# A graph network's first edge stage: a new order of work on every engine, one-hots on VectorE, the second layer's positive part on ScalarE

## The diff under test

The lists of all engines get new lags and a new order, and the deepest lag goes from 12 to 10. All four one-hots of a step are made by one VectorE operation (before, two of them were made by GpSimd). The positive part after the second layer norm goes from VectorE to ScalarE. Two of TensorE's waits go (on onehot_ready and on sq2_done), and the direction of a step is read by load_row instead of value_load.

```diff
         def direction(eng, s):
-            return eng.value_load(dir_s[0:1, bass.ds(s.n(), 1)], min_val=0, max_val=1)
+            return load_row(eng, dir_s[0:1, bass.ds(s.n(), 1)], 1, 1)[0]
...
                         engine.wait_ge(compared, s.n(1, LOT - WINDOW))
-                        engine.wait_ge(onehot_ready, s.n(1, LOT - WINDOW))
                         engine.wait_ge(ea1_turned, s.n(1, LOT - WINDOW))
...
-            def compare(s):
-
-                if s.trip is not None or s.at >= RING:
-                    engine.wait_ge(summed, s.n(1, 1 - RING))
-                for j in range(2):
-                    last = nc.gpsimd.tensor_scalar(onehot[:, s.slot(RING), j, :], iota_f[:, :],
-                                                   rec[:, s.slot(WINDOW), j, R_LOC0:R_LOC0 + 1], None, ALU.is_equal)
-                last.then_inc(onehot_ready, 1)
-
-            pipeline(pool, STEPS, WINDOW, [(0, gather), (8, compare)])
+            pipeline(pool, STEPS, WINDOW, [(0, gather)])
...
                     engine.wait_ge(scaled2, s.n(1, -1))
-                    engine.wait_ge(sq2_done, s.n(T, -T))
...
             def node_sum(s):
                 r, h = s.slot(RING), s.slot(2)
-                engine.wait_ge(h2_ready, s.n(1, 1))
-                engine.wait_ge(onehot_ready, s.n(1, 1))
                 engine.wait_ge(compared, s.n(1, 1))
                 if s.trip is not None or s.at >= 1:
                     engine.wait_ge(added, s.n(T))
+                engine.wait_ge(h2_ready, s.n(1, 1))
...
-            pipeline(pe, STEPS, WINDOW, [(4, turn_ea), (9, second_product), (11, node_sum), (7, turn_v),
-                                         (4, first_product)])
+            pipeline(pe, STEPS, WINDOW, [(4, first_product), (3, turn_ea), (6, turn_v), (7, second_product),
+                                         (9, node_sum)])
...
-            pipeline(act, STEPS, WINDOW, [(4, scale_span), (8, relu1), (10, squares2), (10, deviation2), (4, copy_ea),
-                                          (5, squares1), (6, deviation1)])
+            def relu2(s):
+                rows2 = h2[:, s.slot(2), :, :].rearrange("p t f -> p (t f)")
+                engine.wait_ge(shifted2, s.n(1, 1))
+                A.activation(rows2, rows2, ACT.Relu).then_inc(h2_ready, 1)
+
+            pipeline(act, STEPS, WINDOW, [(3, copy_ea), (9, relu2), (6, relu1), (2, scale_span), (4, squares1),
+                                          (7, squares2), (4, deviation1), (7, deviation2)])
...
-                V.tensor_tensor(onehot[:, s.slot(RING), 2:T, :], iota_f[:, :].unsqueeze(1).to_broadcast([P, T - 2, P]),
-                                rec[:, s.slot(WINDOW), 2:T, R_LOC0:R_LOC0 + 1].to_broadcast([P, T - 2, P]),
+                V.tensor_tensor(onehot[:, s.slot(RING), :, :], iota_f[:, :].unsqueeze(1).to_broadcast([P, T, P]),
+                                rec[:, s.slot(WINDOW), :, R_LOC0:R_LOC0 + 1].to_broadcast([P, T, P]),
                                 ALU.is_equal).then_inc(compared, 1)
...
-            def relu2(s):
-                engine.wait_ge(shifted2, s.n(1, 1))
-                V.tensor_scalar(h2[:, s.slot(2), :, :], h2[:, s.slot(2), :, :], 0.0, None, ALU.max).then_inc(h2_ready, 1)
-
...
-            pipeline(dve, STEPS, WINDOW, [(11, invert2), (3, turn_span), (11, norm2), (6, variance1), (5, floor_span),
-                                          (12, add0), (11, shift2), (12, add1), (5, join), (12, add2), (7, invert1),
-                                          (8, compare), (12, add3), (11, relu2), (7, norm1), (4, clear)])
+            pipeline(dve, STEPS, WINDOW, [(10, add0), (4, floor_span), (5, variance1), (10, add1), (4, clear), (10, add2),
+                                          (4, join), (2, turn_span), (5, invert1), (10, add3), (8, invert2), (5, norm1),
+                                          (8, norm2), (8, compare), (8, shift2)])
```

More of the change, by code:

```diff
@@ L1028, in phase_first_edges @@
         offset, turned_span, scales_ready, floors_ready = sem("e_offset"), sem("e_turned_span"), sem("e_scales_ready"), sem("e_floors_ready")
-        onehot_ready, compared = sem("e_onehot_ready"), sem("e_compared")
+        compared = sem("e_compared")
         ea1_turned, ea1t_ready, v_in_psum = sem("e_ea1_turned"), sem("e_ea1t_ready"), sem("e_v_in_psum")
```

## The program it belongs to

```python
logits = leaky_relu(concat([xn[col], xn[row]]) @ w_att + b_att, 0.01)
flow_in = concat([xn[col], edge_attr])              # 128 + 64 values an edge
def direction(mask, w1, b1, g1, be1, w2, b2, g2, be2):
    attn = masked_softmax(logits, mask[:, None])    # over all edges
    h = attn * flow_in
    h = relu(ln(h @ w1 + b1) * g1 + be1)            # 192 -> 256
    h = relu(ln(h @ w2 + b2) * g2 + be2)            # 256 -> 128
    h = where(mask[:, None], h, 0.0)
    return segment_sum(h, row, num_segments=n)
flow_d2t = direction(row < col, ...)
flow_t2d = direction(row > col, ...)
upd = relu(ln(concat([flow_t2d, flow_d2t]) @ node_w + node_b) * node_g + node_be)
...
```

## The kernel as it stood

| | |
|---|---|
| time, median of 3 runs | 5510.21 us (5500.13 to 5532.28) |
| span of the profiled execution | 5503.0 us |
| TensorE matmuls, share of the span | 76% |
| VectorE / ScalarE / GpSimd, share of the span | 76% / 57% / 71% |
| in 1400 to 2900 us, inside the first edge stage: TensorE / VectorE / ScalarE / GpSimd busy | 1343.86 / 1188.33 / 1063.01 / 1061.94 us of 1500 |
| granted TensorE clock there, share of full speed | 0.97 |

### Profiler output for the unedited kernel

How to read it: one execution, slowest core, us unless ns; L and a number is a source line. 1 busy time by engine, 2 the same in 40 slices (tenths; PEclk the granted TensorE clock), 3 DMA queues, 4 the chain that set the end, 5 groups by cost and what they waited for, 6 DMA issues and landing times. The chain is left out here.

```text
span 5503.0 us, 115391 instructions
## 1 busy us (share of the span) xinstructions
PE 4174.0 (76%) x23535; PEld 2778.4 (50%) x23536; DVE 4176.1 (76%) x9357; ACT 3146.0 (57%) x12311; POOL 3892.4 (71%) x3918
## 2 busy tenths in 40 slices
PE   1454444446988888888889877777777779989998
PEld 1333333335877777777778642323323235555554
DVE  6677777775877777777778667777777678888888
ACT  3111111114777777677767566666666567778777
POOL 2777777776867777667767247777777757777777
PEclk9777777777999999999999569999999988899888
DMA  8343333333323333333335123333333530000000
GB/s 308 120 121 110 115 117 112 120 101 88 106 87 92 88 89 91 88 89 88 92 88 79 33 91 104 108 107 107 108 103 108 107 26 5 4 5 5 4 4 5
DMA packets 272743, 471.01 MB, mean 86 GB/s; under 512 B 94695, under 2 KB 177754, under 8 KB 272298
## 3 DMA queue, kind: packets, MB, share of 16 engines
q0 software_dynamic: 115840, 243.64, 17.1%
q1 hardware_dynamic: 144454, 187.72, 11.5%
q10 hardware_dynamic: 12004, 34.83, 1.6%
HBM read 373.68 MB, written 92.28 MB: 85 GB/s over the span
## 5 line engine op out<-in xcount | busy, mean ns | idle before, releaser
L1075 POOL DMA_INDIRECT e_u<-u_table,e_rec x928 | 960.1, 1035 | 486.3 <-DVE e_v L1263 243.5
L1746 PE MATMUL m_p_q<-m_q,m_onehot 128*128 128x512 f32 x1856 | 905.7, 636 | 311.1 <-DVE mix_sum L1791 268.8
L1684 POOL DMA_INDIRECT m_q<-x_table,m_rec x928 | 896.9, 966 | 297.7 <-issue 272.0
L716 POOL DMA_INDIRECT records<-b_stage,b_islot x832 | 858.0, 1031 | 315.4 <-issue 207.0
L1746 PEld LDWEIGHTS m_p_q<-m_q,m_onehot 128*128 128x128 f32 x1856 | 358.3, 202 | 857.5 <-issue 855.7
L2051 ACT ACTIVATE f_prod<-f_p_u,f_agg 128x64 f32<-128x64 f32 x3136 | 681.1, 378 | 177.7 <-PE f_p_u L1964 163.3
L1791 DVE TENSOR_TENSOR mix_sum<-mix_sum,m_p_q 128x512 f32 x928 | 635.2, 685 | 174.2 <-DVE mix_sum L1791 112.5
L739 ACT COPY b_stage<-b_features 128x256 f32<-128x256 f32 x208 | 84.2, 405 | 961.4 <-DMA records<-b_stage,b_islot 909.4
L1214 ACT ACTIVATE e_h_t<-e_p_turn,gb 128x512 f32<-128x512 f32 x464 | 335.4, 773 | 400.5 <-PE e_p_turn L1121 400.5
L1700 ACT ACTIVATE m_q<-m_q,m_rec 128x160 f32<-128x160 f32 x928 | 320.9, 416 | 368.8 <-DMA m_q<-x_table,m_rec 368.1
L1964 PE MATMUL f_p_u<-f_w,f_x_t 64*128 64x512 f32 x784 | 479.5, 745 | 31.6 <-ACT f_prod L2051 29.3
(11 more groups left out here) (305 smaller groups left out, 9647.1 us busy)
## 6 DMA issues: line engine op xcount, KB each, us to landing
b_line_b<-edge_lines SPq DMA_DIRECT2D x52, 1024.0 KB
records<-b_pad_rec ACTq DMA_DIRECT2D x1, 33408.0 KB, 100.1
e_rec<-records SPq DMA_DIRECT2D x58, 576.0 KB
m_rec<-records SPq DMA_DIRECT2D x58, 576.0 KB
b_features<-in_edge_attr_dram SPq DMA_DIRECT2D x207, 128.0 KB
e_u<-u_table,e_rec POOLq DMA_INDIRECT x928
m_q<-x_table,m_rec POOLq DMA_INDIRECT x928
records<-b_stage,b_islot POOLq DMA_INDIRECT x832, 2.4
```

Of the source, the lines that this page charges most:

```text
L716: nc.gpsimd.indirect_dma_start(dram["rec"], bass.IndirectOffsetOnAxis(ap=islot[0:rows, r, j:j + 1], axis=0), stage[0:rows, r, j, :], None) ...
L1075: nc.gpsimd.indirect_dma_start(u[:, r, j, :], None, dram["u"], bass.IndirectOffsetOnAxis(ap=index[:, q, j, R_COL:R_COL + 1], axis=0)).then ...
L1684: nc.gpsimd.indirect_dma_start(q[:, r, j, 0:QROW], None, dram["x1"], bass.IndirectOffsetOnAxis(ap=index[:, g, j, R_COL:R_COL + 1], axis=0))\
L1746: nc.tensor.matmul(p_q[s.slot(SUMS) * T + j][:, :], onehot[:, s.slot(SUMS), j, :], q[:, r, j, Q_X:QEND], start=True, stop=True).then_inc(s ...
```

## A guess before measuring

TensorE was taken to bound the first edge stage: 79 us less from shorter steps and some 10 us from a shorter pipeline, so 5510 - 89 = 5421 us; predicted 5420 us, range 5345 to 5495.

## On the chip

Change in run time: -3.0%.

The kernel after takes 5333.33 us (median of 4 runs, 5318.97 to 5339.85), beside 5507.06 us of the kernel before in the same series. The ratio is 0.970, with a 95% interval of 0.9667 to 0.9734: 174 us less, where 89 were forecast.

A forecast was written before the change was run, and what follows sets the result against it.

The forecast's parts named there:

- the direction, and the stage: Faster by over 0.5% was given 0.80; the gain was placed in the first edge stage, 232 steps of 7.69 us.
- two gaps that were to shrink: On TensorE: 0.48 us before the node sum, to lose some 0.15; 0.24 us average around span openings, to lose 0.15 to 0.2.
- TensorE waiting for no engine: TensorE's 0.48 us gap before the node sum: only four semaphore waits worked off after seventeen short products; 0.15 should go.
- the 0.24 us a step for spans: TensorE's wait for exponentials, 2.31 us when a span opens, and a slower second product, averaged over eight steps; 0.15 to 0.2 goes.
- no loss: VectorE gives up the positive part and gets two more one-hots, priced at half of a 704 ns addition.
- off the path: GpSimd's part, which included two of the four one-hots, was held not to bound the step; no gain was priced.
- The rival: TensorE's register loads and waits come into the open, ScalarE's extra pass delays span steps: 7.9 us a step, 5560 us; slower 0.09.
- ScalarE had room for the positive part: ScalarE gets the positive part, some 0.7 us a step, and can take it, being busy 1063 of 1500 us.
- 0.34 us a step for 232 steps: First edge stage: a step falls from 7.69 to about 7.35 us, 79 us less in all.
- The 10 us for the shorter pipeline: The pipeline of the edge stage gets two steps shorter, saving some 10 us.
- a mark for how far TensorE can go: Near the edge stage's end TensorE is busy 95.04 of 100 us, taken to show how far the gain can go.

## Afterwards

### Why the time fell twice as far as predicted

**The main cause.** The step before was set by a closed circle of two engines. VectorE's join (which adds TensorE's first product to the gathered rows) waits for that product; the scaling of the sum stands behind the join in VectorE's list; TensorE's turn (the transposes of the scaled rows) waits for that scaling; and the next first product stands behind the turn in TensorE's list. Join to end of scaling 3.60 us, 0.32 to the turn, 1.27 to the first product, 2.25 to the next join: 7.44 us, exactly the step. The new lags let the turn take what VectorE scaled a whole pass earlier (scaled by 2215.67, turned at 2218.00 in the trace), and the circle is open. In the new order VectorE's list must then be short as well: with the positive part at its end it takes 7.53 us, without it 6.42, which is also what TensorE's products take without a gap. The undisturbed step falls from 7.44 to 6.42 us. Of the combinations that were run neither half does it alone: the new order with the old division of work measured 1.0058 of the time before, the new division in the old order 0.994, both together 0.970. With all of the change but the positive part, left at the end of VectorE's list, the kernel took 5584.45 us (1.0187): in that place the one operation costs 1.0187 - 0.970 = 0.049 of the time, some 267 us. With all of the change but two one-hots left on GpSimd it took 5371.64 us (0.9781). That the positive part has to leave VectorE altogether is not shown: in the old kernel, with the turn and what follows it one step later and the positive part in front of the join, VectorE kept it, and undisturbed steps took 6.50 us, though waits for a load of records held the whole at 1.0004. No run put it in another place of the new list.

**Right: the direction, and the stage.** Faster was forecast at 0.80, and 168 of the 174 us lie between the first and the last join of the stage. The direction came out right by luck in part: neither of the two gaps that were to shrink brought the gain, as the next two paragraphs show.

**Wrong: "TensorE waiting for no engine".** This is the step that failed. The prediction took TensorE's own list for the limit, read the 0.48 us gap in front of the node sum as TensorE's own control work on four waits, and priced the loss of one wait at 0.15 us. The trace names no releaser for most of these gaps, yet the node sum behind them starts 0.60 to 0.70 us behind the end of VectorE's positive part step after step, and 20 of them between 1600 and 2800 us are put down to that operation. And the gap was no cost: with the wait for the positive part put last it vanished, the turn behind it waited 0.28 us for the scaling, and the time was 0.9991 of before. The gain per undisturbed step was 1.02 us, not 0.15.

**Wrong: the 0.24 us a step for spans.** The long gap was taken for a wait for the exponentials, once in 8 steps, that the new lags would remove. In the trace before, TensorE's long gaps start their instructions at 2083.97, 2206.97 and 2331.46 us: 123 to 124 us apart, 16 steps, which is the length of the loop's body. They lie at the first instruction of TensorE's list, behind the branch that closes its loop, which the trace shows by itself: 3.61 us from 2202.79 us on. The last exponentials before that gap had ended at 2172.69 us, 34 us earlier. After, the first product opens the list and the gaps lie there, 10 of them in 1200 us, 36.0 us in all, where the turn of the features had 9 with 21.9 us. This term was forecast to fall by 0.15 to 0.2 us a step; the mean step less the median one went from 7.69 - 7.44 = 0.25 to 6.94 - 6.50 = 0.44.

**Wrong: VectorE's exchange of work as "no loss" and no gain.** It was priced by busy time, and VectorE's 40.1 us in 400 of waiting for the first product were taken for slack. They were part of the circle. In the new order the length of its list decides, and the busy time of the positive part, 0.43 us, is not what it weighs at the end of that list: with the wait for the operation before it, and 0.39 us of idle time in front of the next add for which the trace names no engine, it makes the list 1.06 us longer.

**Not priced: the direction load and the one-hots.** The prediction spoke of register loads only as a danger. Reading the direction by load_row alone took 37 us off the old kernel, and value_load put back into the new one cost some 40 us (0.9773 in place of 0.970); in the old kernel the gap of 0.23 us in front of the first product went with the two check instructions that value_load has behind each load. GpSimd's one-hots, "off the path" in the prediction, were not quite: left there, the new order takes 0.008 of the time more.

**The rival.** Loads and waits coming into the open behind short products, 7.9 us a step, did not happen: TensorE shows no gap in an undisturbed step. ScalarE had room for the positive part, as forecast (629 ns an operation, no idle in front of it).

**The sum.** 0.34 us a step for 232 steps was forecast; between 1600 and 2800 us the mean step fell by 7.69 - 6.94 = 0.75 us. The 10 us for the shorter pipeline were not measured by themselves. The window that was read as a mark for how far TensorE can go (2900 to 3000 us, 95.04 busy) is no such mark: over half of it lies behind the loop of the kernel before, whose last branch is at 2944.8 us. TensorE is busy 40.40 of 44.70 us up to there and 53.35 of 54.00 from 2946 us on.

What stays open: how much of the gain the one dropped wait on the squares brings, which no run took alone; whether the positive part could have stayed on VectorE in a better place; and why VectorE's scaling is shorter once the work is divided anew in the old order. It takes 1.15 us there and 1.34 before, in the median of the steps, which is why that kernel gained 35 us where 0 to 10 had been worked out. No run isolates what slowed it.

### What to carry to other kernels

Where engines run fixed lists with semaphores, add up the circles that run through several lists, program order included, and compare them with the step: one that adds up to it is the limit, though each engine shows idle time. A gap on the busiest engine is worth nothing if what comes next waits for the same circle anyway. Once a circle is opened, look for the longest single list next, counted by starts of its instructions from one pass to the next and not by busy time: what an operation weighs there depends on its place in the list.

### What the runs showed that was not expected

- The edge of the loop costs TensorE 2.31 to 2.54 us in the three gaps before and 3.45 to 3.88 us in the three after that lie between 2050 and 2400 us, once in 16 steps, with no other engine named. The trace shows the branch itself: from 1500 us to the loop's end TensorE's takes 3.36 to 3.90 us before and 3.28 to 3.83 after each time the loop goes on, and 0.08 us the last time, while the branches of VectorE, ScalarE and GpSimd take 0.04 to 0.08. So the branch has not grown longer, but TensorE has less left to do when it begins: 1.00 us at 2227.72 us of the kernel after, 1.87 at 2202.79 before. The Trainium skill's page "Runtime: NRT & Kernel Launch" (section "Instruction fetch mechanics") states that a taken branch to a target outside the current window forces a fetch before execution can go on. The trace agrees in the place and the rhythm; the fetch itself no run here shows.
- Behind such a gap TensorE's granted clock is down: 1.00 in 2216 to 2228 us of the kernel after, when TensorE was busy without a break, and 0.50 (1.2 of 2.4 GHz) in 2344 to 2348 us, behind an idle time of 3.88 us. The first product took 3.77 us there and 1.99 otherwise. So the gap costs more than its own length.
- A run can open the limit and still measure nothing: with the turn one step later in the old kernel the median step fell from 7.44 to 6.87 us, and a load of records for which VectorE now waited 70.3 us in 20 waits in 1200 us brought the mean back to 7.67 us.
- Behind the loop the old lists run faster with the circle still closed. From 2947 us on, most steps of the kernel before take some 6.62 us in place of 7.44. In the one that begins at 2953.37 us it is 3.61 us from the join to the end of the scaling, as in the loop, but 0.05 to the turn, 0.93 to the first product and 2.03 to the next join, where it was 0.32, 1.27 and 2.25. These steps are written out in the program, with fixed numbers in their waits, where the loop computes them in registers. So 0.82 of the 7.44 us are hand-overs that the form of the code may shorten; no run tried that inside the loop.
